# Moving one group of four TensorE transposes behind the attention scores in a software-pipelined transformer kernel

### What does this kernel compute?

```python
def attn_layer(x, Wqkv, qs, ksc, Wo):          # 16 heads of 64 channels
    q, k, v = jnp.split(x @ Wqkv, 3, -1)       # split into heads
    q = l2norm(q) * qs
    k = l2norm(k) * ksc
    q = q * cos * scale + rotate_half(q) * sin * scale
    k = k * cos / scale + rotate_half(k) * sin / scale
    out = local_attention(q, k, v)             # windows of 32, each sees itself and the one before
    return out @ Wo

def ffn_layer(x, g, bln, W1, b1, W2, b2):
    xn = (x - mu) / jnp.sqrt(var + 1e-05) * g + bln
    a, gate = jnp.split(xn @ W1 + b1, 2, -1)   # 341 hidden channels
    return a * gelu(gate) @ W2 + b2

for i in range(6):
    x = attn_layer(shift_tokens(x), ...) + x
    x = ffn_layer(shift_tokens(x), ...) + x

# whole model
x = x + 0.5 * stack(layernorm(x))
x = x + retention(layernorm(x))
x = x + 0.5 * stack(layernorm(x))
```

### What does the change do?

In TensorE's slot, `qk_transpose(1, 2)` (four transposes of query chunk 2 of tile c-1) moves from directly behind `qk_transpose(2, 3)` to behind `scores()`, ahead of `p_transpose(3, 0)`. Nothing else is changed: the order on the other engines, the waits and the buffers stay.

```diff
                 if live(c, 2, it):
                     qk_transpose(2, 3)
-                if live(c, 1, it):
-                    qk_transpose(1, 2)
                 if up0_g is not None:
                     ffn_up(up0_g, 0)
                 if up1_g is not None:
                     ffn_up(up1_g, 1)
                 if live(c, 2, it):
                     scores()
+                if live(c, 1, it):
+                    qk_transpose(1, 2)
                 if live(c, 3, it):
                     p_transpose(3, 0)
```

### What does the profiler show before the change?

The page is one execution under the profiler, slowest core; times in us unless marked ns, Lnnn a source line. Parts: engine busy times, 40 slices in busy tenths (PEclk is TensorE's granted clock), DMA queues, the critical chain, the costliest instruction groups (busy, mean ns, idle before and its releaser), DMA issues.

```text
span 3793.7 us, 129350 instructions
## 1 busy us (share of the span) xinstructions
PE 3497.9 (92%) x51660; PEld 1888.3 (50%) x51660; DVE 2843.3 (75%) x6058; ACT 2380.7 (63%) x4153; POOL 2295.1 (60%) x2171
## 2 busy tenths in 40 slices
PE   3799999999999999999676899999999999999997
PEld 2355555545545545555343455555545545545553
DVE  1788878878878878886324888878878878878884
ACT  1567766766756766766202567667667666766674
POOL 0677667657667667664001767666767666766761
PEclk6899999999999999999766999999999999999998
DMA  5000000000000000000100000000001001001000
GB/s 182 10 14 22 22 15 23 20 15 23 20 15 23 20 16 23 21 11 19 35 0 2 12 13 23 22 15 23 22 14 34 12 14 34 12 15 33 13 5 12
DMA packets 50170, 83.76 MB, mean 22 GB/s; under 512 B 7168, under 2 KB 37120, under 8 KB 47232
## 3 DMA queue, kind: packets, MB, share of 16 engines
q1 hardware_dynamic: 49536, 75.05, 6.3%
HBM read 67.69 MB, written 7.34 MB: 20 GB/s over the span
## 4 chain that ended last, share of the span: by engine, by line
PE 81%; issue 10%; DVE 3%; ACT 3%; POOL 1%; DMA 1%; SPq 0%; DVEq 0%; ACTq 0%; POOLq 0%
PE VS L869 18%; PE QA L809 17%; PE TB L828 10%; PE TB L893 7%; PE VS L916 7%; PE TB L852 6%; PE FB L942 3%; PE FB L943 3%; PE FB L951 3%; PE VS L907 2%; ACT KT L448 2%; PE TB L836 1%; PE FB L927 1%; PE FB L932 1%; DMA KT<-in_w_out 1%
## 5 line engine op out<-in xcount | busy, mean ns | idle before, releaser
L330 POOL TENSOR_TENSOR QN<-T 128x512 f32<-128x512 f32 x768 | 979.2, 1275 | 668.0 <-DVE T L595 668.0
L337 POOL TENSOR_TENSOR QN<-QN,RR 128x512 f32<-128x512 f32 x768 | 800.7, 1043 | 316.0 <-DVE RR L616 316.0
L809 PE MATMUL QA<-WQ,Y 128*128 128x512 f32 x1536 | 807.8, 624 | 67.9 <-DVE T L595 25.0
L869 PE MATMUL VS<-MW,Y 128*32 128x512 f32 x6144 | 738.7, 598 | 3.5 <-DVE Z L668 3.5
L434 ACT ACTIVATE SQ<-QA 128x512 f32<-128x512 f32 x768 | 458.7, 597 | 291.4 <-PE QA L809 256.1
L595 DVE TENSOR_TENSOR T<-QA,TAB 128x256 f32<-128x256 f32 x1536 | 571.7, 413 | 4.6 <-issue 4.6
L590 DVE TENSOR_TENSOR T<-QA,TAB 128x512 f32<-128x512 f32 x768 | 523.1, 681 | 47.7 <-issue 20.9
L454 ACT ACTIVATE V<-VS 128x512 f32<-128x512 f32 x768 | 461.2, 600 | 90.9 <-PE VS L869 90.3
L622 DVE TENSOR_TENSOR Y<-TB,Y 64x128 f32<-64x128 f32 x384 | 110.9, 289 | 521.0 <-PE TB L836 518.3
L603 DVE TENSOR_REDUCE SSQ<-SQ 128x8 f32<-128x512 f32 x768 | 487.3, 676 | 0.0
L893 PEld LDWEIGHTS TB<-CST,QN 128*128 128x128 f32 x3072 | 363.1, 142 | 223.1 <-issue 186.4
(11 more groups left out here) (154 smaller groups left out, 4307.2 us busy)
## 6 DMA issues: line engine op xcount, KB each, us to landing
TAB<-in_tables SPq DMA_DIRECT2D x192, 128.0 KB, 2.1
WQ<-in_w_qk SPq DMA_DIRECT2D x48, 256.0 KB, 3.3
MW<-m_dram SPq DMA_DIRECT2D x12, 1024.0 KB, 5.5
m_dram<-QN SPq DMA_DIRECT2D x6, 1024.0 KB, 4.9
W1R<-in_w SPq DMA_DIRECT2D x12, 341.0 KB, 3.4
KT<-in_w_vt SPq DMA_DIRECT2D x6, 512.0 KB, 5.8
KT<-in_w_out SPq DMA_DIRECT2D x6, 512.0 KB, 6.6
W<-in_w SPq DMA_DIRECT2D x12, 192.0 KB, 2.4
```

Of the source, the lines that this page charges most:

```text
L330: po.tensor_tensor(QN[:, n % 2, k, :], T1[:, k, :], T2[:, k, :], ALU.add).then_inc(s_add, 1)
L337: po.tensor_tensor(heads(QN[:, m % 2, k, :]), heads(QN[:, m % 2, k, :]), RR[:, m % 2, 8 * k:8 * k + 8].unsqueeze(2).to_broadcast([P, 8, DH ...
L809: mm(QA[:, k % 2, :], Y[:, j * P:(j + 1) * P], WQ[:, k, :], start=True, stop=True).then_inc(s_qk, 1)
L869: last = mm(VS[32 * q:32 * q + 32, w % 2, :], Y[:, a:a + WIN], MW[:, q, :], start=True, stop=True, tile_position=(0, 32 * q), skip_group_c ...
```

### How fast was the old version?

| what | value |
|---|---|
| median of 3 runs | 3795.51 us (3782.06 to 3807.02) |
| the profiled execution's own time | 3795.51 us |
| its span | 3793.7 us |
| TensorE matmul busy | 3497.9 us, 92% |
| VectorE busy | 2843.3 us, 75% |
| ScalarE busy | 2380.7 us, 63% |
| GpSimd busy | 2295.1 us, 60% |
| chain that ended last, TensorE's share | 81% |
| TensorE busy, 1000 to 1100 us | 98.75 us, granted clock 1.00 |
| TensorE busy, 1500 to 1600 us | 99.50 us, granted clock 1.00 |

### What did the forecast say?

The prediction took TensorE's order of work to bound the stacks. Its sum was 3795.5 us plus 96 x 0.49 = 47 us of lost cover, 3842.5 us; it predicted 3842 us, range 3824 to 3858.

### What happened to the run time?

New time over old: 1.0100, so slower.

The changed kernel took 3825.89 us (median of 8 runs, 3819.69 to 3831.88), the kernel before 3784.99 us (median of 8, 3778.59 to 3807.02). By the medians it is 40.9 us slower. By the means of the same runs (3787.6 and 3825.6 us) it is 38.0 us, which is the ratio 1.0100 on record, with a 95% interval of 1.0079 to 1.0122, or 30 to 46 us. The forecast was 3842 us and 47 us of cost: the time lies 16 us under it, 2 us above the low end of the range, and the cost of 47 us lies just above the interval. Whether the change costs more than 1%, to which the prediction gave 0.76, these runs do not settle.

The account below looks back on a forecast made before the run.

Parts of the forecast that it names:

- TensorE bounds the stacks, and a hole in it adds to the time: Inside the stacks: TensorE, busy 98.75 of 100 us at full clock, sets the pace; any hole adds to the time.
- Only the slots without ffn_up pay: Scores (L907): without ffn_up the wait grows from about 0.28 to 0.77 us; elsewhere ffn_up's two matmuls still cover the copy.
- The size of the term, 96 slots x 0.49 us = 47 us with nothing sure to come back: Scores' wait in slots without ffn_up: four transposes' cover, 0.49 us, lost in 96 slots, 47 us; little comes back.
- the 0.76 on a cost of over 1%: Whole kernel: the chance given to the changed kernel being slower by over 1% was 0.76.
- What comes back: TensorE's other waits: little returns; part of the transposes' wait for GpSimd's QN, 14.5 us in 12 times, may shrink.
- No new wait behind the scores: Behind the scores: chunk 2's copy comes later, but p_transpose and the next query projection precede attend; no new wait expected.
- The level, 3795.5 us: Whole kernel: the starting time to which the prediction added its 47 us was 3795.5 us.
- The way to the other side, 3781 us by later waits that vanish and a queue that hides the hole: TensorE: QN slack and ffn_up 0.49 us earlier; 28.3 us would not grow, 14.5 us would go; no separate chance.

### Why was the prediction right about the cause and too high in its size?

The main cause of the measured 40.9 us is lost cover. TensorE works in order, and the scores wait for ScalarE's copy of key chunk 3 (0.60 us), which can't start before that chunk's transposes end. Query chunk 2's four transposes used to fill that time. In the changed kernel the wait of the scores' first matmul grew from 28.3 to 73.4 us, and the transposes now take their own time behind the scores. Each slot in which nothing else stands between them and the scores became 0.44 us longer, and there are 102 such slots: 44.9 us, less 3.7 us that came back elsewhere.

**TensorE bounds the stacks, and a hole in it adds to the time: right.** The longer wait (45.1 us) less the 3.7 us that another wait gave back is 41.4 us, and the time grew by 40.9 us by the medians and 38.0 us by the means (interval 30 to 46 us). In the two profiled executions alone the span grew by 46.7 us; of that, 5.6 us is TensorE busy time, at a mean granted clock of 0.950 against 0.952, and 41.1 us is idle time.

**Only the slots without ffn_up pay: right.** Where the first matmuls of the feed-forward (ffn_up) stand between the transposes and the scores, they cover the copy by themselves. Moving the transposes only in the slots without ffn_up cost the whole: 3829.51 us, 1.0097 of the kernel before (1.0073 to 1.0121). Moving them only in the slots with ffn_up cost nothing, 0.9996 (0.9980 to 1.0011). Moving two of the four in every slot cost half, 1.0046 (1.0031 to 1.0061). With another piece of work (0.86 us of ffn_down or ffn_centre) as cover and the transposes still moved, the kernel ran in 3753.69 us, below the 3787.08 us of the kernel before, so neither the new place of the transposes nor the later copy of their result is what costs.

**The size of the term, 96 slots x 0.49 us = 47 us with nothing sure to come back: this step failed.** Its price came from a place where eight transposes are followed by matmuls on 32-column tiles; the step there is 0.97 us. Ahead of the full 128 x 128 matmuls of ffn_up the same eight take 0.87 us, and the slot as a whole grew by 0.44 us. Its count came from the rhythm of four slots; the trace has 102 slots without ffn_up, one more than the 101 waits that the prediction had read and taken for a fit to 96. And it put nothing down for what came back, which was 3.7 us. The three errors are 96 x 0.05 = 4.8 us too much, 6 x 0.44 = 2.6 us too little and 3.7 us too much, 5.9 us together; that the second hid part of the others was luck. Put right, the sum is 102 x 0.44 - 3.7 = 41 us, against 40.9 us by the medians. As a share of the kernel before, the 47 us are 1.24%, above the whole interval of the measured ratio, 1.0100 (1.0079 to 1.0122), so the 0.76 on a cost of over 1% is neither borne out nor refuted.

**What comes back: the wrong wait was named.** The prediction expected that the transposes' wait for GpSimd might shrink; it stayed at 14.4 us (14.5 before). What shrank was the wait of attend (probabilities times values) for the copy of chunk 2, from 7.2 to 3.5 us: once in most layers, from about 0.75 to 0.32 us. With the move in the slots with ffn_up alone it was 2.8 us, and with the move in the others alone 8.0. The likely reason, argued and not isolated: ScalarE runs gelu ahead of that copy in the slots with ffn_up, and the matmuls that gelu waits for now start 0.44 us earlier.

**No new wait behind the scores: right, but for one.** The only new wait for another engine there is a single 0.8 us of the probabilities' transposes for a copy of chunk 2.

**The level, 3795.5 us: this is the larger part of the distance in the time.** The forecast 3842 us lay 16.1 us above the measured 3825.9. Of that, 10.5 us is the starting point, a median of three runs that spread over 25 us; eight runs put it at 3785.0 us. The other 5.6 us is the term of the sum, 47 against 40.9 us, less the rounding of the forecast. The range held the time by 2 us.

**The way to the other side, 3781 us by later waits that vanish and a queue that hides the hole: it did not come.** The queue hid nothing: each slot without ffn_up was longer by 0.44 us.

The Trainium skill, page "Perfetto Trace Analysis", section "Matmuls", says that independent groups should go through different PSUM banks so that the evacuation of one overlaps the matmuls of the next. The kernel before does this, and its trace agrees: chunk 2 was transposed into bank 1 during the 1.29 us from chunk 3's first transpose into bank 0 to the scores, and that overlap is what the move took away. The Trainium skill, page "Perfetto Trace Analysis", section "Optimization Strategy", says that a gap that repeats on the engine that should be saturated can mean too few buffers; here the repeating gap was 0.25 us in the kernel before, 0.69 us in the changed one, 0.47 us with half of the group moved, and gone in all but four of the 92 slots that got other work as cover, by the order of the work alone, at the same buffers.

### What carries over to other kernels?

Where an in-order engine makes something, another engine evacuates it, and the first one needs it back, the work that stands between is worth its own length, up to the length of that round trip. Before moving a piece, look at what follows in each kind of slot: the same edit cost 0.44 us in a slot with no other filler and nothing in one with ffn_up as filler. Count such slots in the trace and not from the loop's rhythm: there were 102 and not 96. Price both the moved piece and the hole by steps from start to start, with the same kind of neighbour, and not by the idle bracket; and take the absolute level from more than three runs where the change is about one per cent.

### What was not expected of the hardware and the profile?

The idle bracket understates a hole in TensorE. The 0.25 us of the kernel before were 0.42 us by steps (1.29 us for eight transposes with the wait behind them, 0.87 us without), and a remaining hole of 0.17 us bore no bracket in most of its slots, because a matmul's shown duration reaches past the point at which the next one could have started. When chunk 3's transposes were put ahead of 0.86 us of other work, so that it filled the old holes, the kernel ran 33 us faster than the kernel before, where the brackets had promised 18; some 4 us of it came from the wait of attend.

At the end of a layer a wait costs more than itself. Windows of the kernel before (us, TensorE busy, instructions, granted clock, DMA share, GB/s):

```profile
1114.00:1118.00 4.00, 3.75 (x143) 1.00 0.01 4
1118.00:1122.00 4.00, 0.31 (x3) 0.84 0.47 127
1122.00:1127.00 5.00, 4.77 (x54) 0.50 0.02 6
1127.00:1131.00 4.00, 4.00 (x43) 0.93 0.00 0
```

TensorE stood idle for about 4 us (3.92 us of it shown as a wait for VectorE's Y), and the granted clock then was 0.50, the 1.2 GHz level, in the next 5 us: the 64 matmuls of attend (L828) took 3.56 us there and 1.95 us at full clock (1.00, 2.4 GHz).

```profile
1122.23 2.07 PE L809 MATMUL QA<-WQ,Y 128*128 128x512 f32 x2 [3.92 <-DVE Y L681]
1124.23 3.56 PE L828 MATMUL TB<-V,PT 128*32 128x128 f32 x64
```

The new wait of 0.69 us left the clock alone: over the four slots from 589.00 to 657.20 us of the changed kernel the granted clock is 1.00, and the steps on either side of the wait are those of the kernel before.
